# Scatters that follow their gathers at a shorter distance in three edge stages of a graph network

## The edit

The last argument of `edge_pool` is the distance, in groups, at which the scatters follow the gathers. It goes from 4 to 3 in both message stages, which share one function, and from 3 to 2 in the last edge stage. The attention stage keeps 4. Buffers stay two deep.

```diff
@@ edges_message
             edge_pool(pool, K, groups, [(x, x_src, 0, src_in), (x, x_dst, T, dst_in)], free, table, out,
-                      out_ready, added, 4)
+                      out_ready, added, 3)
@@ edges_convolution
-            edge_pool(pool, K, groups, [(xw, x_dst, T, dst_in)], free, table, out, out_ready, added, 3)
+            edge_pool(pool, K, groups, [(xw, x_dst, T, dst_in)], free, table, out, out_ready, added, 2)
```

## The computation

```python
h = relu(layernorm(x)); x = x + L0(h)   # attention over edges, sums by src
h = relu(layernorm(x)); x = x + L1(h)   # messages: relu([h[src], h[dst], e4] @ W1 + b1) @ W2 + b2, sums by dst, then a gate
h = relu(layernorm(x)); x = x + L2(h)   # messages: leaky([ln(h)[dst], ln(h)[src], e64] @ W1 + b1) @ W2 + b2, sums by dst, feed-forward
h = relu(layernorm(x)); x = x + L3(h)   # xs = h * inv_sqrt; (segment_sum(xs[dst], src) + xs) * inv_sqrt @ W.T
return x
```

## Where the time went without the edit

| what | value |
|---|---|
| time, median of 3 | 5218.2 us (5216.52 to 5219.81) |
| profiled execution, its own time | 5214.59 us |
| its span | 5213.0 us |
| mean granted TensorE clock | 0.793 of full speed |
| PE, PEld busy | 3089.8 us (59%), 2111.9 us (41%) |
| DVE, ACT busy | 2448.6 us (47%), 2582.0 us (50%) |
| POOL busy | 2912.4 us (56%) |
| POOL in 40 slices, tenths | 4777777211677777612222677777601111277776 |
| scatters, mean | 1605 ns (messages, x392), 1609 ns (last stage, x196) |
| gathers, mean | 961 to 987 ns (messages, x784), 996 ns (last stage, x196) |

### Its profile

The page is one execution under the profiler, slowest core; times in us unless marked ns, Lnnn a source line. Parts: engine busy times, 40 slices in busy tenths (PEclk is TensorE's granted clock), DMA queues, the critical chain, the costliest instruction groups (busy, mean ns, idle before and its releaser), DMA issues. The chain is left out here.

```text
span 5213.0 us, 64166 instructions
## 1 busy us (share of the span) xinstructions
PE 3089.8 (59%) x13916; PEld 2111.9 (41%) x13916; DVE 2448.6 (47%) x8681; ACT 2582.0 (50%) x6425; POOL 2912.4 (56%) x2552
## 2 busy tenths in 40 slices
PE   1212222455455445399999688888789999722222
PEld 1111121111333333255555455555567777522222
DVE  3444444699222222178888233323268888611111
ACT  3555555566232233278888333333379999600000
POOL 4777777211677777612222677777601111277776
PEclk9555555799677777699999898899899999955555
DMA  7444444576333333256665333333334444333333
GB/s 277 86 86 87 91 87 99 153 236 218 62 61 60 60 59 62 42 183 204 204 205 187 72 67 66 67 66 65 50 127 141 143 143 141 110 60 60 60 58 46
DMA packets 382547, 567.11 MB, mean 109 GB/s; under 512 B 88418, under 2 KB 192039, under 8 KB 380828
## 3 DMA queue, kind: packets, MB, share of 16 engines
q0 software_dynamic: 180320, 219.93, 22.1%
q1 hardware_dynamic: 194950, 312.71, 18.9%
q10 hardware_dynamic: 7222, 33.88, 1.7%
HBM read 307.63 MB, written 258.63 MB: 109 GB/s over the span
## 5 line engine op out<-in xcount | busy, mean ns | idle before, releaser
L264 POOL DMA_INDIRECT agg<-msg_out,msg_target x392 | 629.3, 1605 | 164.0 <-issue 116.2
L240 PE MATMUL att_sums<-att_val,att_same 128*128 128x130 f32 x784 | 183.9, 427 | 750.8 <-ACT att_val L434 400.0
L240 PEld LDWEIGHTS att_sums<-att_val,att_same 128*128 128x128 f32 x784 | 171.2, 330 | 763.2 <-issue 763.2
L240 PE MATMUL conv_sums<-conv_x_dst,conv_same 128*128 128x128 f32 x784 | 180.2, 423 | 468.0 <-DMA conv_x_dst<-xw,conv_idx 227.3
L876 PE MATMUL msg_p_src<-ident,msg_u 128*128 128x128 f32 x392 | 147.2, 388 | 516.8 <-ACT msg_u L812 516.6
L969 POOL TENSOR_TENSOR gru_inv<-gru_var,power 128x4 f32<-128x4 f32 x98 | 146.7, 1497 | 511.7 <-DVE gru_var L1006 511.7
L1200 POOL DMA_DIRECT2D out_rows<-ff_res x98 | 53.0, 541 | 636.9 <-ACT ff_xw L1364 635.2
L264 POOL DMA_INDIRECT out_rows<-conv_out,conv_target x196 | 315.4, 1609 | 88.8 <-issue 64.4
L240 PEld LDWEIGHTS conv_sums<-conv_x_dst,conv_same 128*128 128x128 f32 x784 | 167.9, 325 | 480.2 <-issue 310.3
L264 POOL DMA_INDIRECT agg<-att_out,att_target x196 | 316.2, 1613 | 77.4 <-issue 58.0
L876 PEld LDWEIGHTS msg_p_src<-ident,msg_u 128*128 128x128 f32 x392 | 76.2, 194 | 536.1 <-ACT msg_u L812 535.6
(11 more groups left out here) (177 smaller groups left out, 10225.3 us busy)
## 6 DMA issues: line engine op xcount, KB each, us to landing
x<-natt_x POOLq DMA_DIRECT2D x98, 262.0 KB, 2.8
gru_x<-x SPq DMA_DIRECT2D x98, 262.0 KB, 2.8
natt_agg<-agg SPq DMA_DIRECT2D x98, 260.0 KB, 3.1
agg<-zero SPq DMA_DIRECT2D x49, 512.0 KB
natt_x<-in_x SPq DMA_DIRECT2D x98, 256.0 KB, 3.0
msg_row<-in_dst_row SPq DMA_DIRECT2D x98, 256.0 KB, 3.4
gru_agg<-agg SPq DMA_DIRECT2D x98, 256.0 KB, 3.2
xb<-gru_xb SPq DMA_DIRECT2D x98, 256.0 KB, 3.3
```

Source lines behind the costliest of these rows:

```text
L240: product = nc.tensor.matmul(sums[:, j, 0:columns], K.same[:, s, i, (j - first) * P:(j - first + 1) * P], rows[:, s, i, :], start=(i == fi ...
L264: pool.indirect_dma_start(table[:, :], bass.IndirectOffsetOnAxis(ap=K.target[:, s, j:j + 1], axis=0), out[:, s, j, :], None, compute_op=AL ...
```

## Timing with the edit

The kernel now needs 14.5% more time.

The changed kernel takes 5973.7 us (5971.8 to 5974.3) against 5217.4 us before: a ratio of 1.1449, 95% interval 1.1429 to 1.1469, 756 us more. The prediction was 5935 us with a range of 5865 to 6000. The profiled execution has a span of 5972.7 us at a mean granted clock of 0.749.

What follows compares the result with a forecast made beforehand. GpSimd, issuing scatters and gathers back to back, was taken to set the pace in the edge stages. 5218 + 273 + 470 - 15 = 5946 us, put at 5935, range 5865 to 6000.

Steps and rivals of the forecast that it cites:

- The wait, forecast for 47 groups in each message stage: Message stages, groups 0 to 46: opening scatter waits 5.8 us (first stage, 273 us) or 10 us (second, 470 us).
- the start of a scatter that has waited: First message stage: GpSimd needs 0.30 us to start its scatter, counted within the 5.8 us wait.
- Two smaller terms of the second stage: Second message stage: 0.64 + 1.98 us of ScalarE's hidden-matmul waits drop out; slower key-adding matmuls cost 1 to 2 us.
- The drains: Each stage's end: two pairs of scatters fewer wait 2.55 us; about 5 us back per stage, 15 us in all.
- The last stage's room: Last edge stage at distance 2: matmuls and copy end about 6 us into a step of about 13.

## Afterwards

### Why the prediction was right, and where it was off

**The main cause.** The kernel became 756 us slower because, in the two message stages, the scatter that opens each of GpSimd's steps now needs sums and targets that ScalarE and VectorE make only after the gathers of the step before have landed. GpSimd, which sets the pace of these stages, waits in program order and issues nothing meanwhile. Its idle time ahead of scatters grew by 280.9 us in the first message stage and 484.9 us in the second; the stages grew by 277.9 and 480.2 us.

**That it is the order and not the distance** was shown from both sides. With a distance of 3 in the first message stage alone, and sums and targets made ahead of the wait for the gathers, the kernel took 5221.2 us and the stage 904.6 us, against 1180.6 us in the changed kernel and 902.7 us before. With the changed kernel's distances and only each half step's gathers issued ahead of its scatters, so that some 9 us of other issues cover the wait, it took 5286.3 us; 62.4 us of the second message stage's loss were left. Making the inputs early was not tried in the second message stage.

**That both inputs count.** The profile puts nearly all of the wait down to the staged targets (278.1 us of the first stage). With these alone made early the kernel still took 5487.3 us and the idle time fell by 5.0 us, as the sums come 0.12 us ahead of the targets.

**The wait, forecast for 47 groups in each message stage: right in its mechanism, somewhat short in its size.** The trace after has it for these 47 groups. In the first stage 5.8 us each were forecast, 273 us; over groups 1 to 45 the opening scatter waited 6.37 us in place of 0.30, so 6.07, which makes 285 us for 47. In the second stage 10 us each were forecast, 470 us; the wait was 10.61 us in place of 0.30, so 10.31, or 485 us.

**The step that was off: the start of a scatter that has waited.** The forecast took 0.30 us for it in the first stage and nothing in the second. In the steps read it started 0.92 to 1.04 us after its last input left. In the first stage this was 0.66 us too little a step, and VectorE made up for part of it: 5.43 us passed from the end of the last gather's issue to the staged target, against 5.81 us in the kernel before. That these two errors nearly met is luck. In the second stage the forecast had the sums as the last input, 10 us after the scatter was due. In the step read they left 9.32 us after, the targets 0.35 us behind them, and the scatter started 0.94 us later still.

**Two smaller terms of the second stage: right.** The forecast dropped 2.62 us of ScalarE's waits for hidden matmuls; in the step read ScalarE's three instructions on these results ran without a wait. It added 1 us for slower matmuls. The sixteen that add equal keys took 3.78 us behind 13.41 us idle, at a granted clock of 0.50, against 1.95 us at 1.00 in the kernel before: the lower and the higher of the clock's two levels, 1.2 and 2.4 GHz. The Trainium skill, "TensorE: Matmul & The Clock Gate", section "What's actually happening", says that the idle default is half clock, 1.2 GHz. The two lengths and the granted clocks agree with that. At 1.95 us the sums would have left by 3319.8 instead of the targets at 3320.99, an estimate of 1.2 us a step or some 56 us: the clock is a part of this stage's loss, not its source. With the gathers issued ahead the sums ran at 0.50 as well, and all but 62.4 us of this stage's 480.2 were gone.

**The drains: right in the message stages, short in the last.** A stage ends with scatters alone, each pair waiting for the pair before. About 5 us back were forecast for each stage, as two of these waits fall away. In the message stages' drains there are five waits in place of seven, 12.6 us in place of 18.2 in the first and 15.8 in place of 20.4 in the second. In the last stage there are three in place of five, but the steps ahead of them wait more, and the stage became only 1.9 us shorter. With the last stage alone at a distance of 2 its scatters were idle 88.8 us, as before, and the kernel took 5215.0 us, a ratio of 0.9996 (0.9986 to 1.0005), which can't tell 5 us from nothing. The term of 5 us measured 0 to 2 us there.

**The last stage's room: right.** Matmuls and copy were forecast to fit into the step; the trace after has 1.9 us in all of waits on the copied sums.

**The number.** The forecast's sum was 5946 us, and 5935 was stated with no reason for the 11 us less. The measured 5973.7 us lie 28 us above the sum; the two waits, 12 and 15 us short, make up most of it.

### What to carry to other kernels

The distance at which an in-order issuer follows its own loads has a floor: count, for each engine that makes its inputs, behind which wait in the step they are made, and if that wait is for what the issuer sent last, one group less turns a free distance into a full round trip in every step. Before shortening it, move the old group's work ahead of the wait for the new group, or put other issues between, and do that for every input: a wait that the profile names after one engine can have a second right behind it. The Trainium skill, "Perfetto Trace Analysis", section "Optimization Strategy" under "Identifying Performance Opportunities", advises finding the gaps on the limiting engine, the semaphore or semaphores behind them, and how to make those dependencies start sooner. Moving targets and sums here, 1180.6 us to 904.6 in the first message stage, agrees with it; moving the targets alone, to which the profile put most of the wait, took only 5.0 us of idle time away.

### What the runs showed of the hardware that was not expected

In the steps read, a scatter on GpSimd that waited for targets or sums started 0.92 to 1.04 us after its last input left (1617.76 to 1618.72 and 3320.99 to 3321.93 in the changed kernel, 3308.86 to 3309.78 with the gathers issued ahead, 1615.29 to 1616.33 with the targets early), while one that finds all inputs there starts 0.30 us after the issue before it. Where the time goes wasn't tried. VectorE's four key comparisons took 1.14 us while GpSimd stood still, and 1.46 to 1.48 us in the kernel before, at a point where GpSimd was issuing; the reason wasn't tried either.
